# Halving two of VectorE's thirteen scores in a group, so that TensorE can turn the adjacency bank by bank

## The chip, the cores and the metric

The kernel is one program on one core of a Trainium2 chip. The metric is device time in microseconds (us), from the start of the program to its end. The engines are TensorE (PE in the profile; its weight loads are PEld), VectorE (DVE), ScalarE (ACT), GpSimd (POOL) and SyncE (SP), with 16 DMA engines. Each engine runs its own instruction list in order, and the lists meet through semaphores.

## The reference, cut to what matters

A graph attention layer with 4 heads, a residual and a layer norm over 8192 nodes, each with 256 features:

```python
support = (inputs @ weight).reshape(-1, H, D).transpose(1, 0, 2)      # H=4, D=64
f1 = einsum('hnd,hd->hn', support, weight_u)[:, None, :]
f2 = einsum('hnd,hd->hn', support, weight_v)[:, :, None]
scores = leaky_relu(f1 + f2, 0.2)
masked = scores * adj                                                # 8192 x 8192 of 0 and 1
e      = where(masked != 0, exp(masked - rowmax), 0)
attn   = e / e.sum(axis=2)
out    = einsum('hnm,hmd->hnd', attn, support) -> (n, H*D), + bias + inputs @ proj_w.T + proj_b
result = layernorm(x + out)
```

The exponential of a leaky sum is a maximum of two products, so a score is made as max(r, q) times the adjacency entry, where r belongs to the output row and q to the source node. That is one instruction for a tile of 128 source nodes by 1024 output rows.

## The kernel before, in words

After a prologue (weights, `support`, the vectors r and q) the work is 8 passes over c, each for 1024 output rows. Within a pass 64 steps over s take 128 source nodes each, and each step has 4 heads h. Four steps make a group (G counts the groups, 16 in a pass, 128 in all), because four adjacency columns lie as four bytes in one 4-byte word.

For each group the adjacency block is fetched as fp8 in two units (two halves of the 1024 output rows), turned by TensorE with 8 transposes (L764) into two PSUM banks, one bank for each unit, and read there by VectorE as the tile `words`: the byte s % 4 of each word is the column of step s. ScalarE also copies each bank to SBUF (`adjT`, L373), for GpSimd, which can't read PSUM, and for TensorE's own mask sums.

A group has 16 scores `e`: VectorE makes 13 (L717, one instruction of 128x1024 each, which reads both banks), GpSimd makes 3 (head 3 of steps 1 to 3, in two instructions, L322 and L332). TensorE multiplies every `e` with the scaled `support` (L839), sums denominators (L855) and masks (L872, L877). ScalarE makes 14 masks in a group from `e` (L424). In pass 0 it also scales `support`, four instructions in a step (L411).

The order is written out by hand. What matters here:

- TensorE turns the adjacency of the next group in step 2 of a group (`turn_adj`), after that step's numerators and the mask sums of the step before. Ahead of its first transpose it waits for `e_ready` to have counted all 13 scores of the group that VectorE is in, as both banks are overwritten, and for ScalarE's copies of that group.
- VectorE waits for both copies of the new group (`adjT_ready` 2G + 2) ahead of the group's first score. The copies are the sign that the banks may be read, and that ScalarE reads them no longer.
- ScalarE makes the two copies ahead of its masks of step 3 of a group (`turn_unit`).
- VectorE has small work between the scores of passes 1 to 7, for the pass before: 16 denominator pieces in steps 5 to 12, 8 row statistics (L679) in steps 39 to 46, 8 aggregates (L683) in 47 and 48, a reciprocal (L687) in step 51, and `shift` (L691, which makes `nmr`) behind the first score of step 52. ScalarE has the second half of the layer norm there (L476, four instructions in step 53 and four in step 57).
- TensorE transposes sums of the pass before (L895) in steps 2, 14, 18, 22 and 26.

Of the kernel before, what the change touches and what calls it, by code (L numbers as in the profile page):

```python
# [8 lines left out]
def build(nc, x, adj, weight, weight_u, weight_v, bias, proj_w, proj_b, out):  # L9
# [7 lines left out]
    H, D = weight_u.shape[0], weight_u.shape[1]  # L17
    KT = F // P
    MT = N // P
    XG = 4  # L20
    NG = MT // XG
    HB = 512
    NC = 2 * HB
# [13 lines left out]
    I = UM // P  # L37
    GC = MT // I
    LAST = H - 1
# [19 lines left out]
    with ctx:  # L59
        def sb(name, shape, dt):  # L60
            return ctx.enter_context(nc.sbuf_tensor(name, shape, dt))

        def sem(name):
            return ctx.enter_context(nc.semaphore(name))
# [13 lines left out]
        q = sb("q", [P, MT, H], fp32)  # L78
# [7 lines left out]
        e = sb("e", [P, EB, NC], fp32)  # L86
        r = sb("r", [P, 2, H, NC], fp32)
# [54 lines left out]
        words = psum[:, XB:XB + 2, :].rearrange("p b n -> p (b n)").bitcast(fp8).rearrange("p (n b) -> p n b", b=I)  # L142
# [47 lines left out]
        adj_turned = sem("adj_turned")  # L190
        adjT_ready = sem("adjT_ready")
        e_ready = sem("e_ready")
        max_ready = sem("max_ready")
        e_ready_last = sem("e_ready_last")
        e_used = sem("e_used")
# [22 lines left out]
        NP = len(POOL_TILES)  # L218
# [5 lines left out]
        def e_slot(S, h):  # L224
            return place[S, h] % ED if (S, h) in place else ED + place_last[S] % EP

        def mask_heads(S):
            return H if S % 2 == 0 else HM

        def mask_count(S, h):  # L230

            return S // 2 * (H + HM) + S % 2 * H + h + 1
# [283 lines left out]
        def _(dve):  # L516
# [11 lines left out]
            for k in range(KT):  # L528
                for w in range(2):
                    link(nc.vector.tensor_tensor(wuv, Bs[:, k, 0:F], uv[:, w, :], ALU.mult))  # L530
                    ins = nc.vector.tensor_reduce(Bs[:, k, F + w * H:F + (w + 1) * H],
                                                  wuv.rearrange("p (h d) -> p h d", d=D), AX.X, ALU.add)
# [160 lines left out]
            def normalise(c, k):  # L693
# [3 lines left out]
                if k % J == J - 1:  # L697
                    ins.then_inc(out_ready, 1)

            def score(c, s, h):  # L700
                S = c * MT + s
                k = place[S, h]
                if h == 0 and s % I == 0:

                    dve.wait_ge(adjT_ready, 2 * (S // I) + 2)
                if c == 0 and s == 0:
                    dve.wait_ge(r0_ready, h + 1)
                if c and s == 0 and h == 0:
                    dve.wait_ge(r_loaded[c % 2], ((c + 1) // 2) * 16)
                if k >= ED:  # L710
                    before, hb = made[k - ED]
                    dve.wait_ge(e_used, before * H + hb + 1)
                    if hb < mask_heads(before):
                        dve.wait_ge(mask_ready, mask_count(before, hb))
                    else:
                        dve.wait_ge(e_used_last, before // I + 1)
                nc.vector.scalar_tensor_tensor(e[:, e_slot(S, h), :], r[:, c % 2, h, :], q[:, s, h:h + 1],  # L717
                                               words[:, :, s % I], ALU.max, ALU.mult).then_inc(e_ready, 1)

            for k, (S, h) in enumerate(made):  # L720
                c, s = S // MT, S % MT
# [29 lines left out]
        def _(pe):  # L751
            def turn_adj(G):

                if G >= CH * GC:
                    return
                if G:

                    pe.wait_ge(e_ready, G * (I * H - NP))
                    pe.wait_ge(adjT_ready, 2 * G)
                for a in range(2):  # L760
                    u = 2 * G + a
                    pe.wait_ge(adj_loaded[u % AB], (u // AB + 1) * 16)
                    for j in range(J):
                        last = nc.tensor.transpose(psum[:, XB + a, j * P:(j + 1) * P], adj_8[:, u % AB, j, :].bitcast(fp32),  # L764
                                                   ident[:, :])
                    last.then_inc(adj_turned, 1)
# [12 lines left out]
            for ki in range(KT):  # L779
                for ko in range(KT):  # L780
                    last = nc.tensor.transpose(psum[:, 7, ki * F + ko * P:ki * F + (ko + 1) * P],
                                               pw[:, ko, ki * P:(ki + 1) * P], ident[:, :])
# [4 lines left out]
            for g in range(NG):  # L787
                pe.wait_ge(xT_sb, g + 1)
                for j in range(XG):
# [3 lines left out]
                    for k in range(KT):  # L793
                        ins = nc.tensor.matmul(psum[:, j % 2, 0:F + 2 * H], xT[:, g % 2, k, j * P:(j + 1) * P],  # L794
                                               Bs[:, k, :], start=(k == 0), stop=(k == KT - 1))
# [3 lines left out]
                    for k in range(KT):  # L799
                        ins = nc.tensor.matmul(psum[:, 2 + j % 2, 0:F], xT[:, g % 2, k, j * P:(j + 1) * P],  # L800
                                               PT[:, k, :], start=(k == 0), stop=(k == KT - 1))
# [12 lines left out]
            for h in range(H):  # L814
# [4 lines left out]
                for j in range(2 * J):  # L819
                    ins = nc.tensor.transpose(psum[:, b + j // J, j % J * P:(j % J + 1) * P],  # L820
                                              r_nat[:, h, j:j + 1].to_broadcast([P, P]), ident[:, :])
                ins.then_inc(r0_psum, 1)
            pe.wait_ge(r0_ready, 2)
            for k in range(H * MT // P):
                last = nc.tensor.transpose(psum[:, 2, k * P:(k + 1) * P],
                                           r_nat.rearrange("p h t -> p (h t)")[:, k * P:(k + 1) * P], ident[:, :])
# [126 lines left out]
```

## Time and profile before

| | |
|---|---|
| time, three runs | 2568.58 us median (2568.53 to 2571.73) |
| the profiled execution's own time | 2571.06 us |
| its span | 2569.3 us |
| granted clock of TensorE over the span | 0.993 |
| busy share: TensorE, VectorE, ScalarE, GpSimd | 96%, 83%, 86%, 87% |
| chain that ended last: TensorE, VectorE, ScalarE, issue | 72%, 10%, 10%, 7% |

The busy share is an average over passes that differ. The chain is followed back from the last instruction; VectorE's 10% in it are stretches in which something waited for a score. In the lists of waits each line gives the engine that sat idle and what ended its idle time. "issue" means that nothing in the profile held the engine. In the timeline equal instructions in a row are one line with their count, and the length of such a line is that of the whole row of them.

### The profile page before, as it was taken

The numbers are of one execution on the slowest core, as the hardware profiler recorded it, in microseconds if no ns is written. First come the engines' busy times: TensorE is split into PE (matmuls) and PEld (weight loads), VectorE is DVE, ScalarE is ACT, GpSimd is POOL, SyncE is SP. The second block draws the span as 40 slices with busy tenths as digits, with TensorE's granted clock in tenths as the row PEclk, the third lists the DMA queues.
The fourth block names the chain that finished last, engine by engine and source line by source line (L and its number), as shares of the span: only waits on it lengthen the run. The fifth ranks groups of instructions, "written<-read, shape, count | busy, mean of one in ns | idle before, by whom it ended". The sixth has DMA issues, their size and how long they took to land.

```text
span 2569.3 us, 57267 instructions
## 1 busy us (share of the span) xinstructions
PE 2468.9 (96%) x23910; PEld 1098.9 (43%) x23910; DVE 2123.3 (83%) x2092; ACT 2220.5 (86%) x2790; POOL 2235.9 (87%) x1064
## 2 busy tenths in 40 slices
PE   7978999999999999999999999999999999999996
PEld 6842222344444444444434444444444444344432
DVE  3367777888888889898988888888898889898886
ACT  1259999999899998989889998989889998999885
POOL 1048888899999999999999999999999999999994
PEclk9989999999999999999999999999999999999998
DMA  5333333534344444443535353534444434343531
GB/s 136 134 76 26 26 26 29 63 26 41 36 51 59 34 42 34 75 34 26 51 42 67 26 50 27 79 30 34 43 42 67 34 34 42 42 34 26 50 34 42
DMA packets 149730, 120.20 MB, mean 47 GB/s; under 512 B 5344, under 2 KB 137696, under 8 KB 149472
## 3 DMA queue, kind: packets, MB, share of 16 engines
q0 software_dynamic: 139776, 83.90, 36.5%
q1 hardware_dynamic: 9696, 32.64, 3.9%
q8 instruction: 188, 3.08, 0.5%
q14 instruction: 70, 0.57, 0.1%
HBM read 300.94 MB, written 16.91 MB: 124 GB/s over the span
## 4 chain that ended last, share of the span: by engine, by line
PE 72%; DVE 10%; ACT 10%; issue 7%; DMA 1%; SPq 0%; DVEq 0%; POOL 0%; ACTq 0%; POOLq 0%
PE psum L839 50%; DVE e L717 9%; ACT mask L424 8%; PE psum L872 5%; PE psum L764 4%; PE psum L855 4%; PE psum L877 2%; PE psum L794 2%; PE psum L800 2%; ACT W L411 1%; PE psum L771 1%; PE psum L895 1%; DMA sumT<-in_L_gnn_proj_b 0%; ACT adjT L373 0%; DMA z<-y_rows 0%
## 5 line engine op out<-in xcount | busy, mean ns | idle before, releaser
L717 DVE SCALAR_TENSOR_TENSOR e<-r,q,psum 128x1024 f32<-128x1024 f32 x1664 | 2009.3, 1273 | 330.5 <-ACT adjT L373 327.5
L424 ACT ACTIVATE mask<-e,negq 128x1024 uint8<-128x1024 f32 x1792 | 1908.6, 1143 | 173.2 <-PE psum L877 173.2
L839 PE MATMUL psum<-e,W 128*32 128x512 f32 x16384 | 1951.0, 594 | 39.3 <-ACT W L411 26.7
L322 POOL TENSOR_SCALAR e<-r,q 128x1024 f32<-128x1024 f32 x384 | 1098.5, 2861 | 105.8 <-PE psum L855 95.4
L839 PEld LDWEIGHTS psum<-e,W 128*32 128x32 f32 x16384 | 681.2, 110 | 938.6 <-issue 508.8
L332 POOL TENSOR_TENSOR e<-e,adjT 128x1024 f32<-128x1024 f32 x384 | 928.2, 2417 | 27.6 <-ACT adjT L373 3.8
L872 PE MATMUL psum<-mask,wM 128*8 128x512 bf16 (+1 forms) x3584 | 395.3, 379 | 0.0
L872 PEld LDWEIGHTS psum<-mask,wM 128*8 128x8 bf16 (+1 forms) x3584 | 140.7, 88 | 268.5 <-issue 154.6
L286 POOL DMA_DIRECT2D adj<-in_adj x256 | 199.9, 781 | 39.3 <-PE psum L764 33.2
L877 PE MATMUL psum<-adjT,wA 128*30 128x512 fp8e4 x1024 | 204.0, 395 | 0.0
L373 ACT COPY adjT<-psum 128x512 f32<-128x512 f32 x256 | 136.8, 586 | 32.9 <-PE psum L764 30.7
L764 PE MATMUL psum<-ident,adj 128*128 128x128 f32 x1024 | 139.9, 280 | 19.4 <-DVE e L717 18.6
L764 PEld LDWEIGHTS psum<-ident,adj 128*128 128x128 f32 x1024 | 109.7, 140 | 77.4 <-DVE e L717 49.0
L855 PE MATMUL psum<-e,cE 128*2 128x512 f32 x1024 | 133.6, 592 | 0.0
L300 POOL DMA_DIRECT2D y_rows<-e x16 | 8.8, 548 | 122.7 <-DVE e L555 122.7
L380 ACT COPY W<-psum 128x256 f32<-128x256 f32 x64 | 23.8, 373 | 101.6 <-PE psum L794 101.6
L555 DVE TENSOR_TENSOR e<-psum,sumT 128x256 f32<-128x256 f32 x64 | 27.2, 425 | 76.6 <-PE psum L800 76.6
L877 PEld LDWEIGHTS psum<-adjT,wA 128*30 128x30 bf16 x1024 | 52.3, 96 | 44.7 <-issue 3.3
L794 PE MATMUL psum<-z,e 128*128 128x264 f32 x256 | 68.5, 391 | 1.4 <-issue 1.4
L411 ACT ACTIVATE W<-W,C 128x64 f32<-128x64 f32 x256 | 67.2, 334 | 0.0
L800 PE MATMUL psum<-z,e 128*128 128x256 f32 x256 | 66.6, 383 | 0.0
L855 PEld LDWEIGHTS psum<-e,cE 128*2 128x2 f32 x1024 | 26.9, 85 | 79.8 <-issue 79.8
(92 smaller groups left out, 471.1 us busy)
## 6 DMA issues: line engine op xcount, KB each, us to landing
adj<-in_adj POOLq DMA_DIRECT2D x256, 256.0 KB, 7.1
r<-r_rows SPq DMA_DIRECT2D x7, 2048.0 KB, 10.4
e<-in_x SPq DMA_DIRECT2D x16, 512.0 KB, 3.6
y_rows<-e POOLq DMA_DIRECT2D x16, 512.0 KB, 2.9
z<-y_rows POOLq DMA_DIRECT2D x16, 512.0 KB, 10.0
out<-z SPq DMA_DIRECT2D x16, 512.0 KB, 2.6
z<-in_L_gnn_weight SPq DMA_DIRECT2D x1, 256.0 KB, 2.8
sumT<-in_L_gnn_proj_w SPq DMA_DIRECT2D x1, 256.0 KB, 8.5
```

Source lines behind the costliest of these rows:

```text
L286: pool.dma_start(adj_8[:, u % AB, :, :], adj_v[c, g, a]).then_inc(adj_loaded[u % AB], 16)
L322: nc.gpsimd.tensor_scalar(e[:, e_slot(S, LAST), :], r[:, c % 2, LAST, :], q[:, s, LAST:H], None, ALU.max).then_inc(max_ready, 1)
L332: nc.gpsimd.tensor_tensor(e[:, e_slot(S, LAST), :], e[:, e_slot(S, LAST), :], adjT[:, G % TG, :, S % I], ALU.mult).then_inc(e_ready_last, 1)
L373: nc.scalar.copy(adjT[:, G % TG, a * HB:(a + 1) * HB, :].rearrange("p n b -> p (n b)").bitcast(fp32), psum[:, XB + a, :]).then_inc(adjT_re ...
L424: nc.scalar.activation(mask[:, S % 2 * H + h, :, 1], e[:, e_slot(S, h), :], ACT.Sign, bias=negq[:, s, h:h + 1]).then_inc(mask_ready, 1)
L717: nc.vector.scalar_tensor_tensor(e[:, e_slot(S, h), :], r[:, c % 2, h, :], q[:, s, h:h + 1], words[:, :, s % I], ALU.max, ALU.mult).then_i ...
L764: last = nc.tensor.transpose(psum[:, XB + a, j * P:(j + 1) * P], adj_8[:, u % AB, j, :].bitcast(fp32), ident[:, :])
L794: ins = nc.tensor.matmul(psum[:, j % 2, 0:F + 2 * H], xT[:, g % 2, k, j * P:(j + 1) * P], Bs[:, k, :], start=(k == 0), stop=(k == KT - 1))
L839: ins = nc.tensor.matmul(psum[t * DT:(t + 1) * DT, h, :], W[:, s, h, k * DT:(k + 1) * DT], e[:, e_slot(S, h), a * HB:(a + 1) * HB], start= ...
L855: ins = nc.tensor.matmul(psum[t * DT:t * DT + ER, DBANK, :], cE[:, s // 2, :], e[:, e_slot(c * MT + s, LAST), a * HB:(a + 1) * HB], start= ...
L872: nc.tensor.matmul(psum[t * DT:t * DT + rows, DBANK, :], wM[:, s, h, :] if h < 2 else wM2[:, s, h - 2, :], mask_bf[:, S % 2 * H + h, a * H ...
L877: ins = nc.tensor.matmul(psum[t * DT:t * DT + M2 + AR, DBANK, :], wA[:, s, :], adjT[:, G % TG, a * HB:(a + 1) * HB, s % I], start=False, s ...
```

## The change

The first score that VectorE makes in a group (step 0, head 0) and the last (step 3, head 2) are each made in two instructions of 128x512, the first on bank 0 and the second on bank 1. The other 11 stay whole. The first score's halves wait for ScalarE's copy of bank 0 and of bank 1, one each. The last score's first half raises a new semaphore, `half_read`. TensorE waits for `half_read` ahead of the four transposes into bank 0, and for `e_ready` ahead of the four into bank 1; its wait for the last group's copies is split in the same way.

```diff
+            def part(c, s, h, n0, n1):
+                return nc.vector.scalar_tensor_tensor(e[:, e_slot(c * MT + s, h), n0:n1], r[:, c % 2, h, n0:n1],
+                                                      q[:, s, h:h + 1], words[:, n0:n1, s % I], ALU.max, ALU.mult)
             def score(c, s, h):
...
-                if h == 0 and s % I == 0:
-                    dve.wait_ge(adjT_ready, 2 * (S // I) + 2)
...
-                nc.vector.scalar_tensor_tensor(e[:, e_slot(S, h), :], r[:, c % 2, h, :], q[:, s, h:h + 1],
-                                               words[:, :, s % I], ALU.max, ALU.mult).then_inc(e_ready, 1)
+                first, last = h == 0 and s % I == 0, h == LAST - 1 and s % I == I - 1
+                if not first and not last:
+                    part(c, s, h, 0, NC).then_inc(e_ready, 1)
+                    return
+                for a in range(2):
+                    if first:
+                        dve.wait_ge(adjT_ready, 2 * (S // I) + a + 1)
+                    ins = part(c, s, h, a * HB, (a + 1) * HB)
+                    if last and a == 0:
+                        ins.then_inc(half_read, 1)
+                ins.then_inc(e_ready, 1)
...
-                if G:
-                    pe.wait_ge(e_ready, G * (I * H - NP))
-                    pe.wait_ge(adjT_ready, 2 * G)
                 for a in range(2):
                     u = 2 * G + a
+                    if G:
+                        if a == 0:
+                            pe.wait_ge(half_read, G)
+                        else:
+                            pe.wait_ge(e_ready, G * (I * H - NP))
+                        pe.wait_ge(adjT_ready, 2 * (G - 1) + a + 1)
                     pe.wait_ge(adj_loaded[u % AB], (u // AB + 1) * 16)
```

In TensorE's list, at the turn of the adjacency in a group with a transpose of sums behind it, before:

```order
L872 MATMUL psum<-mask,wM 14x512 x2
L877 MATMUL psum<-adjT,wA 30x512 x2
L764 MATMUL psum<-ident,adj 128x128 [waits adj_loaded2,adjT_ready,e_ready]
L764 MATMUL psum<-ident,adj 128x128 x3
L764 MATMUL psum<-ident,adj 128x128 [waits adj_loaded3]
L764 MATMUL psum<-ident,adj 128x128 x3
L895 MATMUL psum<-ident,sumT 128x128 [waits turn_taken,den_part,sumT_ready]
```

and now (the lines have moved by 16):

```order
L888 MATMUL psum<-mask,wM 14x512 x2
L893 MATMUL psum<-adjT,wA 30x512 x2
L780 MATMUL psum<-ident,adj 128x128 [waits adj_loaded2,adjT_ready,half_read]
L780 MATMUL psum<-ident,adj 128x128 x3
L780 MATMUL psum<-ident,adj 128x128 [waits adj_loaded3,adjT_ready,e_ready]
L780 MATMUL psum<-ident,adj 128x128 x3
L911 MATMUL psum<-ident,sumT 128x128 [waits turn_taken,den_part,sumT_ready]
```

No instruction of TensorE has moved; the wait for the scores has gone from the first transpose to the fifth, and a wait for the half score stands at the first.

In VectorE's list, around `shift` (`nmr`, behind the first score of step 52), before:

```order
L687 RECIPROCAL rstd<-std 128x8 [waits std_ready]
L717 SCALAR_TENSOR_TENSOR e<-r,q,psum 128x1024 [waits mask_ready,e_used] x2
L717 SCALAR_TENSOR_TENSOR e<-r,q,psum 128x1024 [waits mask_ready,e_used,adjT_ready]
L691 SCALAR_TENSOR_TENSOR nmr<-mv,rstd 128x8 [waits rstd_ready]
L717 SCALAR_TENSOR_TENSOR e<-r,q,psum 128x1024 [waits mask_ready,e_used] x12
```

and now:

```order
L688 RECIPROCAL rstd<-std 128x8 [waits std_ready]
L702 SCALAR_TENSOR_TENSOR e<-r,q,psum 128x1024 [waits mask_ready,e_used]
L702 SCALAR_TENSOR_TENSOR e<-r,q,psum 128x512 [waits mask_ready,e_used]
L702 SCALAR_TENSOR_TENSOR e<-r,q,psum 128x512
L702 SCALAR_TENSOR_TENSOR e<-r,q,psum 128x512 [waits adjT_ready,mask_ready,e_used]
L702 SCALAR_TENSOR_TENSOR e<-r,q,psum 128x512 [waits adjT_ready]
L692 SCALAR_TENSOR_TENSOR nmr<-mv,rstd 128x8 [waits rstd_ready]
L702 SCALAR_TENSOR_TENSOR e<-r,q,psum 128x1024 [waits mask_ready,e_used] x11
```

The last score of one group and the first of the next have become four halves in a row; `nmr` keeps its place behind the first score.

## Rows read from the trace of the kernel before

**Rows 1.** The page's busy line, and its group of VectorE's scores.
```profile
PE 2468.9 (96%) x23910; PEld 1098.9 (43%) x23910; DVE 2123.3 (83%) x2092; ACT 2220.5 (86%) x2790; POOL 2235.9 (87%) x1064
...
L717 DVE SCALAR_TENSOR_TENSOR e<-r,q,psum 128x1024 f32<-128x1024 f32 x1664 | 2009.3, 1273 | 330.5 <-ACT adjT L373 327.5
```

**Rows 2.** List of waits: us in total, times, longest us.
```profile
DVE e L717 <- ACT adjT L373: 327.5, 127, 5.1
...
PE psum L764 <- DVE e L717: 18.6, 34, 0.8
```

**Rows 3.** Timeline of VectorE, pass 3: start us, us, what [idle before <-releaser].
```profile
1091.79 6.05 DVE L717 SCALAR_TENSOR_TENSOR e<-r,q,psum 128x1024 f32<-128x1024 f32 x5 [2.60 <-ACT adjT L373]
...
1110.33 1.28 DVE L717 SCALAR_TENSOR_TENSOR e<-r,q,psum 128x1024 f32<-128x1024 f32 x1 [1.86 <-ACT adjT L373]
...
1128.49 1.28 DVE L717 SCALAR_TENSOR_TENSOR e<-r,q,psum 128x1024 f32<-128x1024 f32 x1 [1.86 <-ACT adjT L373]
...
1201.54 15.58 DVE L717 SCALAR_TENSOR_TENSOR e<-r,q,psum 128x1024 f32<-128x1024 f32 x13 [2.79 <-ACT adjT L373]
1219.91 15.58 DVE L717 SCALAR_TENSOR_TENSOR e<-r,q,psum 128x1024 f32<-128x1024 f32 x13 [2.78 <-ACT adjT L373]
1237.83 13.20 DVE L717 SCALAR_TENSOR_TENSOR e<-r,q,psum 128x1024 f32<-128x1024 f32 x11 [2.34 <-ACT adjT L373]
...
1255.76 1.28 DVE L717 SCALAR_TENSOR_TENSOR e<-r,q,psum 128x1024 f32<-128x1024 f32 x1 [2.02 <-ACT adjT L373]
...
1274.50 1.28 DVE L717 SCALAR_TENSOR_TENSOR e<-r,q,psum 128x1024 f32<-128x1024 f32 x1 [1.85 <-ACT adjT L373]
...
1293.17 1.28 DVE L717 SCALAR_TENSOR_TENSOR e<-r,q,psum 128x1024 f32<-128x1024 f32 x1 [1.85 <-ACT adjT L373]
...
1311.11 1.28 DVE L717 SCALAR_TENSOR_TENSOR e<-r,q,psum 128x1024 f32<-128x1024 f32 x1 [2.02 <-ACT adjT L373]
...
1330.66 15.58 DVE L717 SCALAR_TENSOR_TENSOR e<-r,q,psum 128x1024 f32<-128x1024 f32 x13 [1.85 <-ACT adjT L373]
...
1367.02 3.67 DVE L717 SCALAR_TENSOR_TENSOR e<-r,q,psum 128x1024 f32<-128x1024 f32 x3 [1.85 <-ACT adjT L373]
```

**Rows 4.** Timeline of all engines at a turn of pass 3.
```profile
1270.19 2.45 DVE L717 SCALAR_TENSOR_TENSOR e<-r,q,psum 128x1024 f32<-128x1024 f32 x2
...
1272.70 1.09 PE L764 MATMUL psum<-ident,adj 128*128 128x128 f32 x8 [0.74 <-DVE e L717]
1273.39 1.07 ACT L373 COPY adjT<-psum 128x512 f32<-128x512 f32 x2 [0.98 <-PE psum L764]
...
1273.72 0.16 PEld L839 LDWEIGHTS psum<-e,W 128*32 128x32 f32 x8 [0.17 <-issue]
```

**Rows 5.** Copies by their line (ns min/median/max); VectorE's timeline near the end.
```profile
L373 ACT COPY adjT<-psum x256: 558/586/616, 47.0 to 2523.0; 128x512 f32<-128x512 f32 x128
...
2550.61 2.74 DVE L672 TENSOR_TENSOR z<-psum,rden 128x256 f32<-128x256 f32 x8
```

**Rows 6.** Timeline of all engines at `nmr` in pass 3.
```profile
1309.31 1.10 PE L764 MATMUL psum<-ident,adj 128*128 128x128 f32 x8
...
1312.09 2.39 POOL L332 TENSOR_TENSOR e<-e,adjT 128x1024 f32<-128x1024 f32 x1
1312.31 2.20 DVE L691 SCALAR_TENSOR_TENSOR nmr<-mv,rstd 128x8 f32<-128x8 f32 x1
```

**Rows 7.** Timelines of ScalarE and VectorE, pass 1.
```profile
718.11 1.28 ACT L470 ACT_TABLE_LOAD   x1
...
726.05 1.67 DVE L691 SCALAR_TENSOR_TENSOR nmr<-mv,rstd 128x8 f32<-128x8 f32 x1
```

**Rows 8.** Timeline of all engines, pass 0.
```profile
246.13 15.58 DVE L717 SCALAR_TENSOR_TENSOR e<-r,q,psum 128x1024 f32<-128x1024 f32 x13 [4.48 <-ACT adjT L373]
...
255.66 3.64 PE L839 MATMUL psum<-e,W 128*32 128x512 f32 x32 [1.34 <-ACT W L411]
```

**Rows 9.** Timeline of ScalarE, end of pass 3.
```profile
1342.37 2.07 ACT L476 ACTIVATE z<-z,nmr,rstd 128x256 f32<-128x256 f32 x4
...
1348.50 1.05 ACT L373 COPY adjT<-psum 128x512 f32<-128x512 f32 x2
```

More of the change, by code:

```diff
@@ L192, in build @@
         e_ready = sem("e_ready")
+        half_read = sem("half_read")
         max_ready = sem("max_ready")
```

## The prediction, made before the changed kernel ran

> **What bounds the kernel now.** I read the page's busy line first. TensorE is busy 96% of the span and the three others 83 to 87% [rows 1], so TensorE's own work is the floor and only the time that it loses can be won. Next the list of waits: VectorE waits 327.5 us in 127 pieces for ScalarE's copies, one piece a group [rows 2]. That idle time costs nothing by itself. What costs is TensorE waiting at the turn for VectorE's last score: 18.6 us in 34 pieces [rows 2]. This undercounts, since a TensorE that is late by some tenths still shows the modelled tail of its last matmul as busy. So the loss is taken from periods instead.
>
> VectorE's timeline gives them. Call T the start of a turn. VectorE's first score starts 1.80 us behind it, where the copies are prompt (turn 1272.70 [rows 4], score 1274.50 [rows 3]). So the distance of two first scores is the period of a group. In pass 3 [rows 3]: 1219.91 to 1237.83 to 1255.76 is 17.92 and 17.93, and 1201.54 to 1219.91 is 18.37, a group with a transpose of sums, 0.43 more. VectorE's idle time is over 2 us there: TensorE is the bound. Where that idle time is 1.85 or 1.86, the least there is, the score was what TensorE waited for, and the period is longer. Over TensorE's own need these are: 1091.79 to 1110.33, 0.18 over 18.36; to 1128.49, 0.23; 1255.76 to 1274.50, 0.81; to 1293.17, 0.74; 1311.11 to 1330.66, 1.62; and 1330.66 to 1367.02, 0.50 over two periods. The sum is 4.1 us a pass. The other passes from 1 on repeat the pattern, but the last has no turn at its end: 7 x 4.08 - 0.5 = 28.1 us is all that the change can win.
>
> Pass 0 is another stage. There VectorE idles 4.48 us in a group and TensorE waits for ScalarE's scaling of `support` (1.34 us ahead of one row of numerators) [rows 8]. Nothing in that loop waits for VectorE, so the change is worth nothing in it.
>
> **The slack of a group, before.** VectorE needs 15.58 us for 13 scores in a row [rows 3], a pitch of (15.58 - 1.27) / 12 = 1.192. Its last score ends at 1272.64 and the turn starts at 1272.70, 0.06 later [rows 4]. So of 17.93 us there remain 17.93 - 1.80 - 15.58 - 0.06 = 0.49 us for its small work between scores (0.92 with a transpose of sums). Four row statistics take 1.3, and 1.30 - 0.49 is the 0.81 measured.
>
> **The price of a half.** No STT of 512 stands in the trace. A whole score's pitch is 1024 elements at 0.96 a ns, 1.067 us, and 0.125 besides [rows 3]. If the 0.125 is per instruction, a half has a pitch of 0.533 + 0.125 = 0.658. The other bound is a 256-wide VectorE operation on PSUM: eight in 2.74 us [rows 5] are a pitch of 0.332 with a last one of 0.41, so 0.065 besides its elements, which makes a half 0.598. I take 0.66, as it is the same operation's own row; a half's end then lies some 0.74 behind its start (the whole's 1.27 is 0.08 over its pitch). Two splits in a group make VectorE's work 0.25 us longer.
>
> Here a page of the Trainium skill speaks against the change. "VectorE: DVE Perf Modes", on the TRN2 errata, says that a read's latency is exposed once between instructions, so many small tiles pay it each, and gives 120 cycles plus the elements from PSUM: an estimate of 658 ns for 512 and 1192 for 1024. The trace agrees for the whole score (1.192) and not for the 256-wide row (392 by the rule, 332 measured). By the rule the gain below stands; by the row it is 0.6 us more.
>
> **The change, part by part.**
> First score: ScalarE's copy of bank 0 starts 0.69 behind T and takes 0.59 [rows 4, 5]; VectorE follows 0.03 later, at T + 1.31 in place of 1.80. The second half starts at 1.97 (bank 1's copy, done at 1.76, is no limit), and the second score at T + 2.63 in place of 2.99.
> Last score: its first half starts at T + 2.63 + 11 x 1.192 = T + 15.74 (11 whole scores lie between), plus small work. Bank 0's turn may start 0.74 + 0.06 later, at 16.54; bank 1's at 15.74 + 0.66 + 0.74 + 0.06 = 17.20. TensorE wants bank 1 at 17.93 + 0.49 = 18.42 (eight transposes take 1.09 us [rows 4]; the fifth, near the middle, starts at an estimated 0.49). So bank 1 decides, with a slack of 1.22 us. In terms of a half's pitch p it is 3.86 - 4p. The slack of 0.49 has become 1.22.
> The periods above then go as follows. Small work of 1.30 and 1.23 (0.49 + 0.81 and + 0.74) leaves 0.08 and 0.01 late; 0.18 and 0.23 go. The 0.50 at the pass's end is a late copy, 1.71 behind its turn [rows 9] (1330.66 - 1.80 + 17.93 = 1346.79 is that turn, 1348.50 the copy), since the norm's four instructions hold ScalarE; with the turn ahead no longer late ScalarE is behind at both turns, by 1.0 to 1.1 each. That is under 1.22, so this goes too.
> Edits at nothing: the two added waits on TensorE. At its first transpose three waits already stand with no gap in the groups that it bounds, and one ahead of the fifth without a break in the 1.09. Behind the new wait at the fifth transpose stands all of TensorE's list, but it is passed 1.2 us early in most groups. Bank 0's copy may start earlier where TensorE is late, and ScalarE then sits waiting for bank 1 ahead of its masks, no longer than before.
>
> **The term of `nmr`.** The 1.62 has another cause. `nmr` is 8 elements wide and takes 2.20 us: it starts 0.22 behind GpSimd's L332 and ends with it, 1312.09 + 2.39 against 1312.31 + 2.20 [rows 6]. In pass 1 it starts later and takes 1.67 [rows 7]. So it is blocked while GpSimd's two-operand instruction runs. Where does it fall now? It follows the second half of the first score: T + 1.31 + 2p = T + 2.63 (2.51 with the short half). GpSimd's L332 starts at 1312.09 - 1309.31 = T + 2.78 [rows 6], set by its DMA issues behind the turn, which don't move. So `nmr` comes first by 0.15 us, runs its 0.2 us unblocked, and the 1.62 goes whole. Pass 1 is apart: ScalarE loads a table (1.28 us) [rows 7] and its copies are 0.67 late; `nmr` falls behind L332 there and 1.25 us stay.
>
> The skill's page "SBUF — State Buffer", in who interferes with whom, has the same as a rule: a VectorE instruction with two SBUF inputs contends with a GpSimd one that reads SBUF, and the order of issue decides who blocks. The trace agrees for `nmr` (2.20 us for 8 elements). Without such a rule `nmr` would cost 2.2 wherever it stands, which is the first rival's time.
>
> **The sum.** 28.1 - 1.25 (pass 1's `nmr`) - 7 x 0.09 = 26.2 us. From the profiled execution's 2571.1 this gives 2544.9. That execution ran 2.5 us over the median of the runs, 2568.6, so I forecast 2568.6 - 26.2 = 2542.4 us for a median.
>
> **Rivals.**
> *`nmr` stays blocked.* If it starts 0.15 us later than I have it, or GpSimd takes the port ahead of its recorded start, it ends with L332 as now, and the next score starts at T + 5.12 (1312.31 + 2.20, less 0.08 of overlap, less 1309.31). Then the last half score starts at 5.12 + 11 x 1.192 = 18.23, bank 1's turn at 19.69, 1.27 late: of the 1.62 only 0.35 goes, in each of 6 passes. Gain 26.2 - 7.6 = 18.6, time 2550. For it: the margin is of the size of what I don't know of a half. Against it: every bound puts `nmr` ahead.
> *A bubble at the added wait.* The wait between transposes could break TensorE's run of weight loads by about the 0.17 us that the loads of L839 stand off behind the transposes [rows 4], in each of 111 turns: 19 us of the 26. Time 2561. Against it: the wait for the fifth transpose's unit is there already and shows no break.
> *Slower: the halves cost more than the overlap brings.* By 3.86 - 4p the slack falls under the old 0.49 at p = 0.84. A p of 0.90 would leave 0.26 us of slack, 0.23 less than before, lost in each of the six late groups of a pass: 6 x 7 x 0.23 = 10 us, time 2578. Only a fixed part of 0.37 in place of 0.125 brings that; no row shows one.
> *It doesn't act.* If TensorE's or VectorE's waits in the late groups were for something else than the score and the copies, nothing changes: 2568.6. Against it: 0.06 from the score's end to the turn in each late group.
>
> **How the numbers follow.** Forecast 50%, `nmr` blocked 28%, bubble or a dearer half (up to 0.75) 12%, no effect 6%, slower 4%. The lowest time is all 28 us and 2 us of scatter, 2538.5; with the blocked `nmr` and half of the third case's loss the other end is 2555. A measurement of this kernel tells 0.2%, some 5 us, from no change. Faster: 50 + 28 + 11 = 89%. Within: 7%. Slower: 4%.
>
> **What would show it.** VectorE's halves at a pitch of 0.60 to 0.66. First halves 1.31 behind the turn. Groups with four statistics at 18.0 or less between turns, and pass 0 with VectorE idle over 4 us a group as before. `nmr` at 0.2 us in passes 2 to 7, near 1.7 or more in pass 1; if it stays at 2.2, the first rival is it. VectorE's idle time ahead of a group falls, TensorE's L764 waits for VectorE go to nearly nothing. Plain groups over 17.93 would mean the bubble, and a half over 0.84 the slower case.

## The result, and the profile after

The changed kernel takes 2550.8 us (median of 4 runs, 2549.6 to 2552.1) against 2568.6 (2568.5 to 2571.7): a ratio of 0.9928, 95% interval 0.9916 to 0.9940. That is 17.8 us less, 22 to 15 us by the interval. The forecast was 2542.4; the first rival, in which `nmr` stays blocked, gave 2550.

The profiled execution took 2551.44 us, 19.6 less than that of before. 1.7 of these are not the change's: the stretch up to the first turn in the loop was shorter by that (181.85 us against 183.53), and over the profiled executions of the kernels here it scatters between 179.1 and 183.7. From the first turn of pass 1 to the last turn of all it is 17.4 us less.

The page's busy line and its groups of VectorE's scores and of the turn, after (the scores are now L702, the turn L780, the copies L374, GpSimd's two instructions L323 and L333, and `nmr` L692):

```profile
PE 2465.5 (97%) x23910; PEld 1098.6 (43%) x23910; DVE 2156.8 (85%) x2348; ACT 2220.8 (87%) x2790; POOL 2232.9 (88%) x1064
...
L702 DVE SCALAR_TENSOR_TENSOR e<-r,q,psum 128x1024 f32<-128x1024 f32 (+1 forms) x1920 | 2041.3, 1131 | 278.5 <-ACT adjT L374 276.8
...
L780 PE MATMUL psum<-ident,adj 128*128 128x128 f32 x1024 | 142.9, 280 | 1.3 <-DVE e L702 1.3
```

Against [rows 1, 2]: 256 instructions more on VectorE, 32 us more of busy time in its scores (2041.3 against 2009.3, 0.125 for each of 256), and 51 us less of its idle time ahead of a group. TensorE's own idle time at the turn has gone from 18.6 us to 1.3.

The timeline of VectorE in pass 3, after, to be read as [rows 3]: the distance of two first halves is a group's period.

```profile
1084.71 6.17 DVE L702 SCALAR_TENSOR_TENSOR e<-r,q,psum 128x512 f32<-128x512 f32 x6 [2.34 <-ACT adjT L374]
...
1103.07 1.41 DVE L702 SCALAR_TENSOR_TENSOR e<-r,q,psum 128x512 f32<-128x512 f32 x2 [1.43 <-ACT adjT L374]
...
1121.01 1.41 DVE L702 SCALAR_TENSOR_TENSOR e<-r,q,psum 128x512 f32<-128x512 f32 x2 [1.38 <-ACT adjT L374]
...
1248.26 1.41 DVE L702 SCALAR_TENSOR_TENSOR e<-r,q,psum 128x512 f32<-128x512 f32 x2 [1.77 <-ACT adjT L374]
...
1266.20 1.41 DVE L702 SCALAR_TENSOR_TENSOR e<-r,q,psum 128x512 f32<-128x512 f32 x2 [0.81 <-ACT adjT L374]
...
1284.36 1.41 DVE L702 SCALAR_TENSOR_TENSOR e<-r,q,psum 128x512 f32<-128x512 f32 x2 [1.09 <-ACT adjT L374]
...
1302.29 1.40 DVE L702 SCALAR_TENSOR_TENSOR e<-r,q,psum 128x512 f32<-128x512 f32 x2 [1.76 <-ACT adjT L374]
...
1321.31 15.83 DVE L702 SCALAR_TENSOR_TENSOR e<-r,q,psum 128x512 f32<-128x512 f32 x15 [0.81 <-ACT adjT L374]
...
1357.40 3.79 DVE L702 SCALAR_TENSOR_TENSOR e<-r,q,psum 128x512 f32<-128x512 f32 x4 [1.10 <-ACT adjT L374]
```

1084.71 to 1103.07 is 18.36 and to 1121.01 17.94: the 0.18 and 0.23 of the denominators' groups are gone. From 1248.26 on: 17.94, 18.16, 17.93, 19.02 (1302.29 to 1321.31), and 36.09 for the next two. Over TensorE's own 17.93 this leaves 0.23 behind the statistics, 1.09 behind `nmr` and 0.23 in the period after it, 1.55 us a pass in place of 4.08. Seven passes: 28.1 - 10.9 = 17.2, against the 17.8 of the medians and the 17.4 between the turns.

The turn at 1264.79, with work of 1.30 us in its group, shows how the bank-by-bank turn looks when VectorE is late:

```profile
1264.79 0.42 PEld L780 LDWEIGHTS psum<-ident,adj 128*128 128x128 f32 x4 [0.45 <-DVE e L702]
1264.79 1.31 PE L780 MATMUL psum<-ident,adj 128*128 128x128 f32 x8
1265.45 0.42 PEld L780 LDWEIGHTS psum<-ident,adj 128*128 128x128 f32 x4 [0.24 <-DVE e L702]
1265.48 1.25 ACT L374 COPY adjT<-psum 128x512 f32<-128x512 f32 x2 [0.19 <-PE psum L780]
```

The first four transposes are on time (period 17.94); the second four start 0.66 behind them in place of 0.49. The 0.17 shows up in the next period, as 0.23. The remaining 0.05 comes only where the row of transposes is broken, which is all that there is of a bubble.

And at `nmr`, to be read against [rows 6]:

```profile
1300.88 1.09 PE L780 MATMUL psum<-ident,adj 128*128 128x128 f32 x8
...
1302.07 1.56 POOL L287 DMA_DIRECT2D adj<-in_adj  x2
...
1303.61 2.47 DVE L692 SCALAR_TENSOR_TENSOR nmr<-mv,rstd 128x8 f32<-128x8 f32 x1
1303.64 2.40 POOL L333 TENSOR_TENSOR e<-e,adjT 128x1024 f32<-128x1024 f32 x1
```

`nmr` starts 2.73 behind its turn (3.00 before), 0.03 ahead of GpSimd's L333, and still ends with it. It has become longer by as much as it starts earlier. In pass 4 GpSimd's L333 comes later, 3.05 behind the turn, so that `nmr` is 0.32 ahead of it. That is twice the margin that the prediction counted on, and `nmr` is held all the same:

```profile
1594.48 2.75 DVE L692 SCALAR_TENSOR_TENSOR nmr<-mv,rstd 128x8 f32<-128x8 f32 x1
1594.80 2.39 POOL L333 TENSOR_TENSOR e<-e,adjT 128x1024 f32<-128x1024 f32 x1
```

In pass 7 the first half itself starts 1.76 behind its turn, and `nmr` 3.08, which is 0.32 behind L333's start.

### The profile page after: what moved, and what is told of

Read it like the earlier page. It is cut to its first block, busy times and chain, and to the rows that moved or that the text cites. A ratio compares the mean times of both kernels' runs of the same rounds, so it can differ in the third digit from the quotient of the medians.

```text
span 2549.6 us, 57650 instructions
## 1 busy us (share of the span) xinstructions
PE 2465.5 (97%) x23910; PEld 1098.6 (43%) x23910; DVE 2156.8 (85%) x2348; ACT 2220.8 (87%) x2790; POOL 2232.9 (88%) x1064
## 4 chain that ended last, share of the span: by engine, by line
PE 85%; ACT 8%; DVE 3%; issue 3%; DMA 1%; SPq 0%; POOL 0%; DVEq 0%; ACTq 0%; POOLq 0%
PE psum L855 61%; PE psum L888 7%; ACT mask L425 6%; PE psum L780 4%; PE psum L871 4%; PE psum L893 3%; DVE e L702 3%; PE psum L810 2%; PE psum L816 2%; ACT W L412 1%; PE psum L911 1%; PE psum L787 1%; DMA sumT<-in_L_gnn_proj_b 0%; DMA z<-y_rows 0%; ACT adjT L374 0%
## 5 line engine op out<-in xcount | busy, mean ns | idle before, releaser
L702 DVE SCALAR_TENSOR_TENSOR e<-r,q,psum 128x1024 f32<-128x1024 f32 (+1 forms) x1920 | 2041.3, 1131 | 278.5 <-ACT adjT L374 276.8
L323 POOL TENSOR_SCALAR e<-r,q 128x1024 f32<-128x1024 f32 x384 | 1097.3, 2858 | 100.1 <-PE psum L871 89.6
L333 POOL TENSOR_TENSOR e<-e,adjT 128x1024 f32<-128x1024 f32 x384 | 927.8, 2416 | 27.3 <-ACT adjT L374 3.5
L287 POOL DMA_DIRECT2D adj<-in_adj x256 | 199.7, 780 | 30.1 <-PE psum L780 26.3
L374 ACT COPY adjT<-psum 128x512 f32<-128x512 f32 x256 | 138.1, 585 | 13.8 <-PE psum L780 10.6
L780 PE MATMUL psum<-ident,adj 128*128 128x128 f32 x1024 | 142.9, 280 | 1.3 <-DVE e L702 1.3
L780 PEld LDWEIGHTS psum<-ident,adj 128*128 128x128 f32 x1024 | 109.4, 141 | 60.4 <-issue 43.4
```

The source lines that it names most:

```text
L287: pool.dma_start(adj_8[:, u % AB, :, :], adj_v[c, g, a]).then_inc(adj_loaded[u % AB], 16)
L323: nc.gpsimd.tensor_scalar(e[:, e_slot(S, LAST), :], r[:, c % 2, LAST, :], q[:, s, LAST:H], None, ALU.max).then_inc(max_ready, 1)
L333: nc.gpsimd.tensor_tensor(e[:, e_slot(S, LAST), :], e[:, e_slot(S, LAST), :], adjT[:, G % TG, :, S % I], ALU.mult).then_inc(e_ready_last, 1)
L374: nc.scalar.copy(adjT[:, G % TG, a * HB:(a + 1) * HB, :].rearrange("p n b -> p (n b)").bitcast(fp32), psum[:, XB + a, :]).then_inc(adjT_re ...
L702: return nc.vector.scalar_tensor_tensor(e[:, e_slot(c * MT + s, h), n0:n1], r[:, c % 2, h, n0:n1], q[:, s, h:h + 1], words[:, n0:n1, s % I ...
```

## The experiments

Each time is a median; the ratio is that of a run's kernel to the kernel before on the same chip, with its 95% interval. The kernel before stood between 2568.6 and 2570.5 in these runs, so kernels are compared with each other by the ratio. The changed kernel's is 0.9928.

**nmr moved to another place of GpSimd's work.** In the changed kernel `nmr` goes behind the fourth score of step 52.

```diff
-                    if h == 0 and s == 52:
+                    if h == 3 and s == 52:
                         shift(c - 1)
```

> The changed kernel with one line moved: nmr (8 elements, two SBUF inputs) stands behind the fourth score of step 52, no longer behind the first. There GpSimd is in its one-tensor instruction L323, not in the two-tensor L333. Theory, the port: nmr's 2.47 us is time blocked behind GpSimd's adjacency DMA issues and L333 (it ends 0.03 us behind L333 wherever it starts), so it takes about 0.2 us in its new place, and the group after it loses nothing in place of 1.09 + 0.22 us. Seven passes: 2550.8 - 9.4 = 2541.4 us. Rival: nmr's duration is its own (a start-up of such an instruction, or the wait for the reciprocal), and it takes over 2 us there too: 2550 to 2552. Second rival: L323 blocks it as well, then it ends with L323 and the kernel is slower than 2551.

Measured: 2542.5 us, 0.9889 (0.9874 to 0.9904), 10 us less than the changed kernel by the ratios. VectorE and GpSimd behind the turn at 1298.05:

```profile
1304.37 0.55 DVE L692 SCALAR_TENSOR_TENSOR nmr<-mv,rstd 128x8 f32<-128x8 f32 x1
...
1300.81 2.40 POOL L333 TENSOR_TENSOR e<-e,adjT 128x1024 f32<-128x1024 f32 x1
1303.79 2.83 POOL L323 TENSOR_SCALAR e<-r,q 128x1024 f32<-128x1024 f32 x1 [0.57 <-PE psum L871]
```

So the 2.2 to 2.5 us were not `nmr`'s own. It took 0.55 beside L323, and 0.16 in pass 1, where it came 0.65 us later within L323. In passes 2 to 7 it ended 1.13 us behind L323's start every time, whether it had started 0.58 behind it (0.55 long) or 0.93 (0.20 long, in pass 7). So L323 holds it too, but only for its first 1.13 us; the second rival, held to L323's end, is out. All that a pass still loses is 0.23 behind the statistics.

**Where the first half's wait stands.** The wait for bank 0's copy is written ahead of the buffer's two waits, not behind them.

```diff
                 k = place[S, h]
+                if first:
+                    dve.wait_ge(adjT_ready, 2 * (S // I) + 1)
...
-                    if first:
-                        dve.wait_ge(adjT_ready, 2 * (S // I) + a + 1)
+                    if first and a:
+                        dve.wait_ge(adjT_ready, 2 * (S // I) + 2)
```

> The changed kernel, with the first half's wait for the copy of bank 0 written ahead of its waits for the buffer, no longer behind them. In the changed kernel that wait became a separate semaphore instruction (1.315 to 1.365 behind the turn) and the half started at 1.41; in the kernel before the wait sat on the score itself, which started 0.03 behind the copy. Theory, order of waits: the half starts at 1.31, all of a group's scores 0.10 earlier; the slack of a group rises from 1.12 to 1.22 us, so the late statistics groups lose 0.13 in place of 0.22 a pass: gain under 1 us, 2550. nmr then starts at 2.63. Theory, blocked by GpSimd's DMA issues and L333 together: nmr still ends with L333. Rival, a race for the port against L333 alone (recorded start 2.76): nmr goes first, takes 0.2 us, and the time is about 2542. Rival to the order of waits: 1.41 is ScalarE's latency to a half, and nothing moves.

Measured: 2552.3 us, 0.9928 (0.9915 to 0.9940), no difference from the changed kernel. The trace shows the small effect that the time can't:

```profile
1300.66 1.09 PE L781 MATMUL psum<-ident,adj 128*128 128x128 f32 x8
...
1301.97 1.41 DVE L702 SCALAR_TENSOR_TENSOR e<-r,q,psum 128x512 f32<-128x512 f32 x2 [1.76 <-ACT adjT L374]
1303.30 2.53 DVE L692 SCALAR_TENSOR_TENSOR nmr<-mv,rstd 128x8 f32<-128x8 f32 x1
1303.40 2.39 POOL L333 TENSOR_TENSOR e<-e,adjT 128x1024 f32<-128x1024 f32 x1
```

The first half starts 1.31 behind the turn, as the prediction had it, and the loss behind the statistics falls from 0.23 to 0.14. `nmr` starts at 2.64, 0.10 ahead of L333, and is held all the same. So the 0.10 was not what decided.

**Each half of the change alone.** In the first kernel the last score is whole and TensorE waits for it ahead of all eight transposes; in the second the first score is whole and waits for both copies.

```diff
-                first, last = h == 0 and s % I == 0, h == LAST - 1 and s % I == I - 1
+                first, last = h == 0 and s % I == 0, False
...
                         if a == 0:
-                            pe.wait_ge(half_read, G)
-                        else:
                             pe.wait_ge(e_ready, G * (I * H - NP))
```

> Only the first score of a group is split; the last is whole, and TensorE waits for it ahead of all eight transposes. The second score starts 2.73 behind the turn (2.99 before the change), so the slack of a group is 17.93 - 2.73 - 13.11 - 1.27 - 0.06 = 0.76 us (0.49 before, 1.12 with both). Losses a pass: statistics groups 0.54 and 0.48, nmr 1.62 as before (it stays pinned to L333, and what follows it is unchanged), the late copy 0.27: 2.9 of the 4.1, gain 7 x 1.2 = 8 us, 2560. If the first split does nothing: 2568.6; if it does nearly all: 2552.

Measured: 2561.9 us, 0.9966 (0.9953 to 0.9978), 9 us less than before.

```diff
+                if h == 0 and s % I == 0:
+                    dve.wait_ge(adjT_ready, 2 * (S // I) + 2)
...
-                first, last = h == 0 and s % I == 0, h == LAST - 1 and s % I == I - 1
+                first, last = False, h == LAST - 1 and s % I == I - 1
```

> Only the last score of a group is split, with TensorE's turn bank by bank; the first score is whole and waits for both copies. Slack: the last score's first half starts at 2.99 + 13.11 = 16.10, bank 1 may be turned 1.46 later at 17.56, wanted at 18.42: 0.86 us. Losses a pass: statistics 0.49 and 0.38, nmr 1.27, late copy 0.2: 2.4 of 4.1, gain 7 x 1.7 = 12 us, 2557. This half helps behind nmr (0.35 us a pass) and the first one doesn't. If the last split does nothing: 2568.6; nearly all: 2552.

Measured: 2558.4 us, 0.9952 (0.9940 to 0.9965), 12 us less than before. VectorE's first instructions of three groups in pass 3, with the first score split alone, and then with the last alone:

```profile
1252.29 1.41 DVE L702 SCALAR_TENSOR_TENSOR e<-r,q,psum 128x512 f32<-128x512 f32 x2 [1.89 <-ACT adjT L374]
1270.77 1.41 DVE L702 SCALAR_TENSOR_TENSOR e<-r,q,psum 128x512 f32<-128x512 f32 x2 [1.47 <-ACT adjT L374]
1289.18 1.41 DVE L702 SCALAR_TENSOR_TENSOR e<-r,q,psum 128x512 f32<-128x512 f32 x2 [1.47 <-ACT adjT L374]
```

```profile
1251.48 1.28 DVE L702 SCALAR_TENSOR_TENSOR e<-r,q,psum 128x1024 f32<-128x1024 f32 x1 [1.89 <-ACT adjT L374]
1269.87 1.28 DVE L702 SCALAR_TENSOR_TENSOR e<-r,q,psum 128x1024 f32<-128x1024 f32 x1 [1.37 <-ACT adjT L374]
1288.18 1.28 DVE L702 SCALAR_TENSOR_TENSOR e<-r,q,psum 128x1024 f32<-128x1024 f32 x1 [1.37 <-ACT adjT L374]
```

The periods behind the statistics are 18.48 and 18.41 in the first (0.55 and 0.48 over 17.93; expected 0.54 and 0.48) and 18.39 and 18.31 in the second (0.46 and 0.38; expected 0.49 and 0.38). Both halves do what the slack formula gives them.

**The price of a split.** Four more scores of each group in halves, on no wait.

```diff
+                if h == 1:
+                    part(c, s, h, 0, HB)
+                    part(c, s, h, HB, NC).then_inc(e_ready, 1)
+                    return
                 if not first and not last:
```

> The changed kernel with four more scores of every group in halves (head 1 of each step), on no wait and for nothing: it prices a split. A split costs VectorE 0.125 us, so 0.50 a group, and the slack of a group falls from 1.12 to 0.62 us. Losses a pass: statistics groups 0.68 and 0.62, nmr 1.76, late copy 0.4, two denominators groups none: 3.5 in place of 1.55, 14 us over seven passes, 2565. If halves cost nothing besides their elements: 2551. If a split costs over 0.15 the kernel is at 2569 or above.

Measured: 2566.4 us (10 runs, 2564.6 to 2570.1), 0.9989 (0.9980 to 0.9999), nearly all of the gain given back. VectorE's line of a whole group is

```profile
1328.04 16.33 DVE L702 SCALAR_TENSOR_TENSOR e<-r,q,psum 128x512 f32<-128x512 f32 x19 [0.81 <-ACT adjT L374]
```

against 15.83 with 15 instructions in the changed kernel and 15.58 with 13 before: 0.125 us for each split, with two splits in a group and with six. The price of a half's fixed part was right.

**What holds `nmr`.** It is put between the two halves of step 52's first score, 0.66 us earlier than the changed kernel has it.

```diff
-                    if h == 0 and s == 52:
-                        shift(c - 1)
...
                         ins.then_inc(half_read, 1)
+                    if c and s == 52 and first and a == 0:
+                        shift(c - 1)
```

> The changed kernel with nmr between the two halves of step 52's first score, so it is issued some 2.07 us behind the turn, 0.7 us ahead of GpSimd's two-tensor L333 (2.76) but inside the adjacency DMA issues of GpSimd's list (1.19 to 2.74). Theory, DMA issue blocks too: nmr is held from the issues on through L333 and again ends near 5.19; the time stays 2550 to 2552 (the second half of the first score now also comes late, 0.65 more is lost in the group, up to 4 us: 2555). Rival, a race against L333 alone: nmr takes about 0.2 us, the group loses nothing, about 2542.

Measured: 2557.4 us, 0.9951 (0.9935 to 0.9968), 6 us more than the changed kernel, and above the 2555 that the expectation allowed. Between the turns of passes 1 to 7 it is 4.5 us more, 0.65 a pass as expected; the rest is not in the loop. VectorE and GpSimd in pass 4, where L333 is late:

```profile
1596.49 0.75 DVE L702 SCALAR_TENSOR_TENSOR e<-r,q,psum 128x512 f32<-128x512 f32 x1 [1.76 <-ACT adjT L374]
1596.55 1.56 POOL L287 DMA_DIRECT2D adj<-in_adj  x2
1597.15 3.40 DVE L692 SCALAR_TENSOR_TENSOR nmr<-mv,rstd 128x8 f32<-128x8 f32 x1
1598.13 2.40 POOL L333 TENSOR_TENSOR e<-e,adjT 128x1024 f32<-128x1024 f32 x1
```

Eight elements, issued 0.98 us ahead of L333, are held for 3.40 us until L333's end. That reads as the expectation had it: the DMA issues (L287) are what GpSimd does in that time. But L333 stood in GpSimd's list there too, and by the trace it waited for nothing more: its wait for ScalarE's copies was met 1.77 behind the turn, and `nmr` started at 2.07. One more kernel takes it away. It is the last one, with step 53's GpSimd score made to wait for `nmr`:

```diff
                 pool.wait_ge(max_ready, i + 1)
+                if S // MT and S % MT == 53:
+                    pool.wait_ge(nmr_ready, S // MT)
```

> As e8_nmr_between (nmr between the halves, issued 2.07 us behind the turn), and GpSimd's L333 of step 53 waits for nmr, so that it cannot be what holds nmr. What stands beside nmr is then GpSimd's two adjacency DMA issues alone (about 1.2 to 2.74). Theory, the issues hold it: nmr ends near 2.75 to 2.9, 0.7 to 0.8 us long, and L333 follows. Theory, the queued L333 held it: nmr takes 0.16 to 0.25 us. Either way the group is late by little: 2542 to 2544 us.

Measured: 2541.6 us, 0.9889 (0.9872 to 0.9905). In pass 4 (GpSimd's two-tensor instruction is L335 here and `nmr` L694):

```profile
1588.65 0.75 DVE L704 SCALAR_TENSOR_TENSOR e<-r,q,psum 128x512 f32<-128x512 f32 x1 [1.77 <-ACT adjT L376]
1588.71 1.56 POOL L287 DMA_DIRECT2D adj<-in_adj  x2
1589.32 0.16 DVE L694 SCALAR_TENSOR_TENSOR nmr<-mv,rstd 128x8 f32<-128x8 f32 x1
1589.39 3.13 DVE L704 SCALAR_TENSOR_TENSOR e<-r,q,psum 128x512 f32<-128x512 f32 x3
1590.29 2.41 POOL L335 TENSOR_TENSOR e<-e,adjT 128x1024 f32<-128x1024 f32 x1
```

`nmr` takes 0.16 us in the midst of the same DMA issues. The theory of the earlier expectations, that the DMA issues hold it as well, has fallen: it is the two-tensor instruction, already free to go and standing behind the DMA issues, that held `nmr` up to a microsecond ahead of its own recorded start. In this pass L335 itself started no later for its wait (3.05 behind the turn, as L333 before), and `nmr` took 0.16 in all seven passes.

**The small work without the halves.** First `nmr` alone, behind the fourth score of step 52, in the kernel before:

```diff
-                    if h == 0 and s == 52:
+                    if h == 3 and s == 52:
                         shift(c - 1)
```

> The kernel before (no halves) with nmr behind the fourth score of step 52. Theory: nmr's stall goes (1.62 a pass), but the turn that is no longer late then finds ScalarE behind with its copies, 1.0 us over the 0.49 of slack that whole scores leave, so about 0.5 comes back: 1.1 x 7 = 8 us less than before, 2561. Rival: all of the 1.62 stays won, 11.5 us, 2557.

Measured: 2557.5 us, 0.9955 (0.9939 to 0.9972), 12 us less. The rival was right and the expectation off by one term: the late copy's 0.5 us is lost once a pass, at whichever turn it comes first, not a second time. (`nmr` started 0.84 behind L322, the one-tensor instruction of this kernel, took 0.29 and ended 1.13 behind L322's start again.)

Then `nmr` and the eight row statistics, moved into the idle time that VectorE has ahead of each group's copies:

```diff
-                    if h == 0 and 39 <= s < 39 + 2 * J:
-                        row_stats(c - 1, s - 39)
+                    if h == LAST - 1 and s in (43, 47):
+                        for j in range(J):
+                            row_stats(c - 1, (s - 43) // 4 * J + j)
...
-                    if h == 0 and s == 52:
+                    if h == LAST - 1 and s == 51:
                         shift(c - 1)
```

> The kernel before (no halves) with the small work in VectorE's idle time ahead of the copies: nmr behind the last score of step 51, four row statistics behind the last scores of steps 43 and 47. Theory: what costs is small work inside the scores, not the whole scores; what is left a pass is the denominators' 0.18 + 0.23 and some 0.55 at the late copies, 1.0 of 4.1: 22 us less than before, 2547, which is more than the halves alone gave (2551). Rival: the gap exists only because of the whole last score, the moved work pushes the next group's first score, and the gain is under half of that, above 2558.

Measured: 2547.3 us (2543.7 to 2548.6), 0.9913 (0.9898 to 0.9928). Without a single half the kernel is at least as fast as the changed one; the intervals of the two ratios overlap, and between the turns of passes 1 to 7 it is 4.8 us faster. VectorE in pass 3:

```profile
1262.79 13.20 DVE L717 SCALAR_TENSOR_TENSOR e<-r,q,psum 128x1024 f32<-128x1024 f32 x11 [1.03 <-ACT adjT L373]
...
1280.71 1.28 DVE L717 SCALAR_TENSOR_TENSOR e<-r,q,psum 128x1024 f32<-128x1024 f32 x1 [0.77 <-ACT adjT L373]
...
1298.64 15.58 DVE L717 SCALAR_TENSOR_TENSOR e<-r,q,psum 128x1024 f32<-128x1024 f32 x13 [1.94 <-ACT adjT L373]
```

The idle time ahead of a group with statistics has shrunk to 1.03 and 0.77, and the periods are TensorE's 17.92 and 17.93.

**Both, and pass 0.** The halves with the wait first, and the small work moved as above into the gap, the idle time ahead of the copies:

> The changed kernel with the wait for bank 0 first, nmr moved behind the last score of step 51, and the eight row statistics behind the last scores of steps 43 and 47 (four each): the small work stands in the idle time that VectorE has ahead of each turn's copies (over 1.4 us). Theory: small work that lies in that gap costs no slack, all of passes 1 to 7 is TensorE's own 17.93 (18.36 with a transpose of sums), gain over the changed kernel 1.55 x 7 = 10.8 us: 2540. nmr falls beside GpSimd's one-tensor L323 and takes under 0.6 us. Rival: statistics behind the last score delay the next group's first half (four take 1.34 us and the gap is 2.1 less late copies), and a part comes back: 2543.

Measured: 2541.4 us, 0.9889 (0.9874 to 0.9904). No group of passes 1 to 7 is then over TensorE's need by more than 0.02 us, but for the one that begins in pass 0, where 0.5 is left. By the time alone this can't be told from the kernel with `nmr` moved. In the gap `nmr` takes 0.16 us, but in pass 4, where L323 comes late, it takes 0.37 and ends 1.13 behind L323's start, as above.

Last, the same with `support` of pass 0 scaled by VectorE, a group of steps in one instruction, behind the last score of the group before:

```diff
+                if c == 0 and h == LAST - 1 and s % I == I - 1 and s + I < MT:
+                    part_W = W[:, s + 1:s + 1 + I, :, 0:D]
+                    nc.vector.tensor_tensor(part_W, part_W, C[:, s + 1:s + 1 + I, :].unsqueeze(3).to_broadcast([P, I, H, D]),
+                                            ALU.mult).then_inc(W_group, 1)
...
-                        scale_W(s)
+                        if s < I:
+                            scale_W(s)
...
-                        pe.wait_ge(W_scaled, s + 1)
+                        if s < I:
+                            pe.wait_ge(W_scaled, s + 1)
+                        else:
+                            pe.wait_ge(W_group, s // I)
```

> As e6_gap, and in pass 0 VectorE scales the support for a whole group of steps in one instruction of 1024 elements behind the last score of the group before, in place of 16 instructions on ScalarE (which scales for the first four steps alone). Theory, pass 0 is bound by ScalarE (20.06 a group): without 4.2 us of scaling a group there it goes at TensorE's 17.93 too: 15 x 2.13 = 32 us less, about 2509. Rival: the two-input instruction is blocked by GpSimd, or blocks it, and the gain is a third of that or less: 2530.

Measured: 2510.0 us (2508.8 to 2510.4), 0.9767 (0.9752 to 0.9781): 60 us less than before, 31 less than the same kernel without this step. Busy times of TensorE, its loads, VectorE, ScalarE and GpSimd from 203 to 443 us, in the changed kernel and then in this one (the last three figures are the granted clock, the DMA share and GB/s):

```profile
203.00:443.00 240.00, 218.92 (x2156) 69.26 (x2156) 189.97 (x180) 233.96 (x382) 206.62 (x96) 1.00 0.34 28
```

```profile
203.00:443.00 240.00, 240.00 (x2413) 103.80 (x2415) 230.51 (x215) 211.84 (x215) 229.77 (x109) 1.00 0.40 32
```

ScalarE was full in pass 0 (234 of 240 us) while TensorE had 21 us to spare; now TensorE is full.

## Why the prediction was right, and where it was wrong

The direction and the range held. The gain was put 8 us too large, nearly all from one step.

- **What can be won.** 4.08 us a pass, 28.1 in all, and nothing in pass 0. Right: the kernel with halves and the small work in the gap loses nothing more in passes 1 to 7 and gains 28 to 29 us. The change alone won 17.4 of them. Pass 0 stayed ScalarE's in the changed kernel.
- **The price of a half.** Taken as a pitch of 0.66, measured as (1.41 - 0.75) = 0.66. The larger bound, with all of the 0.125 per instruction, was the right one; four more splits a group confirmed it. The bound from the 256-wide instruction (0.60) was not. The 120 cycles plus the elements of the Trainium skill's page "VectorE: DVE Perf Modes", on the TRN2 errata, an estimate of 658 ns for the half, agree with the trace.
- **The first half's start.** Forecast 1.31 behind the turn, measured 1.41. The step failed in that it took the old wait's 0.03 us for the new one. The new wait for bank 0 stands last in the program, where the old wait for both copies stood first. In the trace it is in a semaphore instruction of its own, together with the wait for the masks, which ran from 1.31 to 1.36, before the score went at 1.41. With the wait written first it was 1.31. The slack was 1.12 in place of 1.22 and the statistics lost 0.23 in place of 0.09: 7 x 0.14 = 1 us of the 8. The second group with statistics stood at 18.16, where 18.0 or less was forecast. With the wait first they lost 0.14, the 0.08 of the first group and the 0.05 of the broken row of transposes.
- **The late copy and the denominators.** 0.50, 0.18 and 0.23 go to nothing: right. With `nmr` moved away the copies of the two turns at the pass's end start 1.70 and 1.72 behind them in pass 3, 1.0 later than the usual 0.69, which is under the slack of 1.12, and the periods are 17.93 and 17.94. In the changed kernel itself only the second is late. The added waits of TensorE cost nothing in the groups that it bounds.
- **`nmr` comes first.** This is the step that failed. Of the 1.62 us a pass 0.30 went (1.09 and, in the period after it, 0.23 are left), where the whole was forecast: 6 passes of 1.3 are 7.8 us, the rest of the miss. The prediction compared two recorded starts, 2.63 and 2.78, and took the earlier for the winner. The first rival's condition was put as 0.15 us of delay, "or GpSimd takes the port ahead of its recorded start", and the second half of that sentence is what the runs show: with starts 0.03, 0.10, 0.32, 0.7 and 0.98 us ahead of L333 `nmr` was held to L333's end, and with L333 made to wait for it, at the same place, it took 0.16. The margin of 0.15 us was never one. In pass 7, which the prediction counted in, `nmr` came behind L333's start besides. In pass 1, where the prediction had it blocked, 1.41 us are left for the 1.25 forecast. The rival's own numbers come near: 1.27 us left a pass and 2550 us, against 1.32 and 2550.8.
- **The rule on the shared port.** The Trainium skill's page "SBUF — State Buffer" (who interferes with whom) says that the order of issue decides who blocks. The trace agrees that the two contend (2.47 us for 8 elements, 0.16 with L333 kept back). Read by the starts in the timeline, though, the order of issue foretold the wrong winner: an L333 that was free to go counted as ahead up to 0.98 us before its row began.
- **The bubble.** Forecast as a rival at 0.17 us in each turn; measured 0.05 where TensorE really waits between the banks, and nothing elsewhere. The slower case asked for a half's pitch of 0.84, and it was 0.66.

What stays open: when GpSimd's L333 begins to hold `nmr`. It did not while its wait was unmet; it did, by 2.07 behind the turn, once its waits were met at 1.77 and DMA issues stood ahead of it. No run tries a start of `nmr` ahead of 1.77. Open too is why L323 holds `nmr` for its first 1.13 us and no longer.

## What to carry to other kernels

Work out the slack of a loop from rows (the bound engine's period less the other engine's chain) before pricing an edit: where `nmr`'s place was not in question, every kernel here but one came out within 2 us of the small work less the slack, and that one (`nmr` alone moved in the kernel before) missed by 3.5 through a late copy counted twice. Look first for idle time that recurs at a fixed place, and move small work into it: here that gave at least as much as splitting instructions, without the 0.125 us of a split. Two recorded starts, here up to 0.98 us apart, do not say who gets a shared port; give the small instruction a place where the other engine has no two-tensor instruction ready, or make that one wait for it. And an engine that is full in one pass alone (ScalarE in pass 0) hides behind the averages of the page; here it was worth 31 us, more than the 28 of the rest together.

## What the runs showed of the hardware that was not expected

- A two-input VectorE instruction of 8 elements was held for up to 3.40 us by a two-tensor GpSimd instruction whose row starts 0.98 us after its own; with that one kept back by a semaphore it took 0.16 us, beside the same DMA issues.
- A GpSimd instruction with one tensor (L323 or L322) held the same VectorE instruction too, but only until 1.13 us behind its own start: 0.55, 0.37, 0.29 and 0.20 us long for starts 0.58, 0.76, 0.84 and 0.93 behind it, and 0.16 for starts of 0.99 and more.
- The order in which an instruction's waits are written counts: a half score started 0.03 us behind the copy's end where that wait was written first, and 0.13 behind it where it was written last and became an instruction of its own.
- The fixed part of a score was 0.125 us of pitch whatever its width (1.192 for 1024 elements, 0.66 for 512).
